# The next chunk's GpSimd rows moved ahead of the sum, the router's weight split ahead of the last finish

### What does this kernel compute?

```python
x = x + layernorm(mix(layernorm(x)))
x = x + layernorm(moe(layernorm(x)))
# in mix, beside the MLP:
hs = layernorm(x, w, b);  z, xb, B, C, dt = split(hs @ W_in)
state = state * dA_t + (dt_t * x_t) B_t          # per head, over the sequence
y_t   = state . C_t + D * xb_t
yg    = y * silu(z);  attn = rmsnorm(yg) * norm_w @ W_out
# in moe: router softmax, top 2 of 8 experts, and a shared expert
```

### What was edited?

In the chunk loop GpSimd makes `xdt` and `xw` of chunk c+1 together (`steps`), after `dx` = D times x and ahead of its wait for VectorE's sum; before, `xdt` stood behind the gate product and `xw` behind the norm's factor. In the last block VectorE makes the low part of the router's weights (`wsh`), the normed rows of turned block 1 and the low parts of turned block 0 ahead of `finish_b` of chunk 2 instead of behind it.

```diff
 # VectorE
                     elif i == NB - 1:
                         normed(0)
+                if i == NB - 1:
+                    dve.wait_ge(wsh_hi, 1)
+                    dve.tensor_tensor(wsh[:, 1], w12_sh[:], wsh[:, 0].bitcast(F32), ALU.subtract).then_inc(wsh_lo, 1)
+                    normed(1)
+                    low(0)
                 finish_b(i, CH - 2)
...
             dve.sem_inc(y_used, 2)
-            dve.wait_ge(wsh_hi, 1)
-            dve.tensor_tensor(wsh[:, 1], w12_sh[:], wsh[:, 0].bitcast(F32), ALU.subtract).then_inc(wsh_lo, 1)
-            normed(1)
-            low(0)
             low_y(NB - 1, CH - 1)
 # GpSimd
                     if c >= 2:
                         finish(c - 2)
+                    if c < CH - 1:
+                        steps(c + 1)
                     pool.wait_ge(dx_ready, i * 4 + c + 1)
                     pool.wait_ge(t2_done, i * 4 + c + 1)
                     pc.link(pool.tensor_tensor(dx[:], t2[:], dx[:], ALU.add))
...
                     pool.tensor_tensor(yg[:], dx[:], sz[:, c, :], ALU.mult).then_inc(yg_ready, 1)
-                    if c < CH - 1:
-                        decayed(c + 1)
-                    else:
+                    if c == CH - 1:
                         finish(c - 1)
                     pool.wait_ge(ssq_ready, i * 4 + c + 1)
...
                     pool.tensor_tensor(rr[:, 3:4], rr[:, 1:2], nhalf[:, 0:1], ALU.pow).then_inc(rr_ready, 1)
-                    if c < CH - 1:
-                        weighted(c + 1)
```

More of the change, by code:

```diff
@@ L978, in low_y, with low @@
                                   ALU.subtract).then_inc(ynl_ready, 1)
+            def low(n):
+                for k in range(KD):
+                    dve.wait_ge(fhi_ready, 2 * n + k + 1)
+                    dve.tensor_tensor(fr[RO[n]][:, 1, k, :], TT[n % 2][k][:, :], fr[RO[n]][:, 0, k, :].bitcast(F32),
+                                      ALU.subtract).then_inc(flo_ready, 1)
             for i in range(NB):
```

### Where does the old version spend its time?

The page is one execution under the profiler, slowest core; times in us unless marked ns, Lnnn a source line. Parts: engine busy times, 40 slices in busy tenths (PEclk is TensorE's granted clock), DMA queues, the critical chain, the costliest instruction groups (busy, mean ns, idle before and its releaser), DMA issues.

```text
span 975.1 us, 14730 instructions
## 1 busy us (share of the span) xinstructions
PE 884.3 (91%) x4944; PEld 697.1 (71%) x4953; DVE 631.5 (65%) x1369; ACT 418.8 (43%) x844; POOL 560.4 (57%) x704
## 2 busy tenths in 40 slices
PE   2889989989989989999999998899979999999970
PEld 1668768868868868867867867678857777777760
DVE  4986866866876875875875885888523333232486
ACT  1752652652652552553552552561113333333265
POOL 2377387387387387387387267302347777777243
PEclk9999999999999998999998998999999999999995
DMA  7000100100100100100000041151423223233576
GB/s 250 1 1 1 44 1 1 44 1 1 44 1 1 44 1 1 44 0 2 1 1 1 1 129 46 66 146 44 160 73 102 102 102 103 102 102 102 200 250 203
DMA packets 42072, 61.42 MB, mean 63 GB/s; under 512 B 4807, under 2 KB 32295, under 8 KB 41759
## 3 DMA queue, kind: packets, MB, share of 16 engines
q1 hardware_dynamic: 32123, 37.22, 11.8%
q0 software_dynamic: 7056, 19.28, 6.1%
q10 hardware_dynamic: 2836, 4.18, 1.4%
HBM read 37.60 MB, written 23.07 MB: 62 GB/s over the span
## 4 chain that ended last, share of the span: by engine, by line
PE 69%; DVE 18%; POOL 5%; issue 3%; ACT 2%; DMA 1%; SPq 0%; DVEq 0%; POOLq 0%; ACTq 0%
PE W L787 9%; PE Y L645 6%; PE W L495 4%; PE W L497 4%; PE W L496 4%; PE Y L840 3%; PE O L840 3%; PE X L488 3%; PE O L732 2%; PE X L632 2%; PE Y L732 2%; PE W L461 2%; DVE g_lo L1068 2%; PE I L756 2%; DVE mid L1046 2%
## 5 line engine op out<-in xcount | busy, mean ns | idle before, releaser
L787 PE MATMUL W<-w_s,he_sh 128*128 x300 | 101.4, 460 | 1.7 <-ACT he_sh L1535 1.7
L1711 POOL DMA_INDIRECT xl<-normed_x,gidx x75 | 73.7, 982 | 31.6 <-issue 21.0
L1046 DVE TENSOR_TENSOR_SCAN mid<-X,ident 128x512 f32<-128x512 f32 x64 | 77.6, 1220 | 19.3 <-PE X L612 17.6
L1725 POOL DMA_INDIRECT routed_y<-ob,sidx x72 | 71.2, 988 | 28.9 <-issue 19.2
L1281 DVE TENSOR_TENSOR he_sh<-he_sh,W 128x176 f32<-128x176 f32 x74 | 25.0, 338 | 89.5 <-ACT he_sh L1526 85.9
L495 PE MATMUL W<-split_h,split_w 128*128 128x512 f32 x176 | 80.8, 459 | 0.9 <-DVE partsT L1038 0.2
L645 PEld LDWEIGHTS Y<-xdt,M 128*128 128x128 f32 x512 | 71.7, 224 | 12.6 <-issue 9.1
L645 PE MATMUL Y<-xdt,M 128*128 128x128 f32 (+1 forms) x512 | 75.5, 310 | 0.1
L1674 POOL TENSOR_TENSOR dx<-t,dx 128x512 f32<-128x512 f32 x32 | 41.4, 1293 | 59.2 <-DVE t L1093 59.2
L1526 ACT ACTIVATE he_sh<-W 128x176 f32<-128x176 f32 x74 | 23.5, 317 | 117.2 <-PE W L787 117.2
L787 PEld LDWEIGHTS W<-w_s,he_sh 128*128 128x128 f32 x300 | 56.6, 190 | 22.2 <-issue 2.4
(11 more groups left out here) (317 smaller groups left out, 2744.6 us busy)
## 6 DMA issues: line engine op xcount, KB each, us to landing
yl<-routed_y SPq DMA_DIRECT2D x32, 256.0 KB, 3.5
xa<-x SPq DMA_DIRECT2D x8, 512.0 KB, 4.0
w_s<-w SPq DMA_DIRECT2D x1, 2816.0 KB, 9.7
mixed_x<-xa SPq DMA_DIRECT2D x5, 512.0 KB, 2.9
xa_rest<-mixed_x SPq DMA_DIRECT2D x5, 512.0 KB, 6.5
shared_y<-yst SPq DMA_DIRECT2D x10, 256.0 KB, 2.1
sl<-shared_y SPq DMA_DIRECT2D x20, 128.0 KB, 3.9
out<-xa_rest SPq DMA_DIRECT2D x20, 128.0 KB, 3.0
```

The costliest lines, as they stand in the source:

```text
L787: mm = pe.matmul(bk[:, 0:w], xT[:, k, :], w12_s[:, k, cols], start=(k == 0), stop=(k == KD - 1))
L1046: dve.tensor_tensor_scan(L[:, h, :], X[(h + 1) % 2][:, :], ident4[:, :, :].rearrange("p c t -> p (c t)"), 0.0, ALU.mult, ALU.add).then_inc ...
L1711: pool.indirect_dma_start(xl[:, n % XL, :], None, xn_dram, column(gidx, min(n, SJ - 1))).then_inc(s_g[n % XL], 16)
L1725: pool.indirect_dma_start(yr_dram, column(sidx, n), ob[:, n % 4, :], None).then_inc(s_sc[n % 4], 16)
```

### What were the times without the change?

| what | value |
|---|---|
| time, median of 3 runs | 972.75 us (969.81 to 973.72) |
| the profiled execution's own time, and its span | 977.22 us, 975.1 us |
| busy: TensorE, VectorE, GpSimd, ScalarE | 884.3, 631.5, 560.4, 418.8 us |
| granted TensorE clock, mean | 0.959 |
| chain that ended last: TensorE, VectorE, GpSimd | 69%, 18%, 5% |
| TensorE idle ahead of `X`<-`xw` (L632), whole kernel | 28.0 us, 8 times |

### What was predicted before the run?

TensorE was taken to bound the chunk loop, except for one stop per block. Some 4 us a block, 32 us in eight, plus about 1.5 us at the end gave 972.75 - 33.5 = 939 us, range 930 to 950 us.

### Did it help?

Faster: a run takes 3.1% less time than it did.

The kernel after takes 941.64 us (median of 4 runs, 940.93 to 944.56) against 973.24 us before (median of 4 runs, 969.81 to 975.01): a ratio of 0.9685, 95% interval 0.9651 to 0.9719, or 31.6 us less. That is inside the forecast range of 930 to 950 us.

The account below looks back on a forecast made before the run.

Parts of the forecast that it names:

- The stop of 3.46 us goes: Chunk 1 of each block: TensorE's 3.46 us wait for GpSimd's weighted rows vanishes, both products fitting into GpSimd's idle time.
- The slow product behind the stop comes back: 1.2 us a block: Chunk 1 on TensorE: the product within the chunk falls from 3.20 to 2.00 us, returning 1.2 us a block.
- Some is returned in chunk 3: 0.6 us: Chunk 2's early products delay GpSimd's sum by up to 1.7 us; TensorE then waits about 0.6 us before chunk 3's transposes.
- The end of the last block: 1.5 us: Kernel's end: TensorE's 2.1 us wait for VectorE's normed rows shrinks, as they are made before the finish; about 1.5 us.
- The way to the other side, GpSimd as the pace: Chunk loop: 24 pairs each delay GpSimd's sum 2.1 us, TensorE waiting; 50 against 28 us saved, about 995 us; slower: 0.02.

### Why was the prediction right, with three terms mis-sized?

The main cause of the measured outcome: the kernel works through eight blocks of four chunks (0 to 3), and once in each block, in chunk 1, TensorE stood still for 3.5 us (28.0 us in all) until GpSimd had made the weighted rows `xw`, and ran at a lower granted clock behind that stop. With the decayed and the weighted rows (`xdt`, `xw`) made in GpSimd's own idle time the wait is gone, and the time fell from 973.24 to 941.64 us. With these two products made early in chunk 0 alone, and VectorE's part of the change as it is (the split of the router's weights, normed rows and low parts ahead of the last finish), the kernel took 939.35 us, so chunk 0 holds all of the loop's gain. With GpSimd's part alone, without VectorE's, it took 944.98 us; of the 3.3 us more, the traces put about 0.65 us down to VectorE's part, and 2.0 us to a later start that the edit does not touch.

- **The stop of 3.46 us goes.** It did, in every block: the trace of after has no wait for `xw` on TensorE. 3.46 us times eight is 27.7 us. The sum in chunk 0 was not delayed: the two products took 2.5 us there, not the 2.1 us of the prediction, as the decayed rows took 1.49 us instead of 1.04, and still fitted into the 2.79 us. The prediction also named the right product: with only the decayed rows moved, the stop stayed at 3.2 us.
- **The slow product behind the stop comes back: 1.2 us a block.** The mechanism was right, the size was not: the term was mis-sized. With the stop filled by three products whose results nothing reads, everything else as before, the kernel took 958.89 us against 975.30 us beside it, which is 16.4 us or 2.05 us a block. That size is rough: the interval of the ratio allows 9 to 20 us, and chunk 1 in the two traces gives 20.0 us. The prediction took its size from one product of one block, and block 5 was a mild one: there chunk 1 took 14.44 us, while the eight blocks of that trace go up to 15.9 us. The clock was low for more than that one product, too: the granted clock over the 4.02 us behind the stop of block 5 was 0.58, and over the 4 us behind the stop it was 0.50 in six of the eight blocks, which is the lower of TensorE's two levels, 1.2 of 2.4 GHz. The Trainium skill ("TensorE: Matmul & The Clock Gate", section "What's actually happening") says that the slow clock is the default and activity releases it; the trace agrees, with 1.00 in the same place once the stop was filled.
- **Some is returned in chunk 3: 0.6 us.** It was mis-sized as well. The early products of chunk 2 did delay the sum, but by more than the prediction's 1.7 us: it started 6.77 us behind chunk 2's first TensorE product instead of 4.43 us, 2.3 us later, as GpSimd also entered that chunk 0.5 us later than before. TensorE waits 1.03 us for the normed chunk `ygn` in chunk 3, and chunk 3 with the start of the next block grew by 1.1 us in all, from 41.74 to 42.86 us. Another 0.44 us is waited for `ygn` in chunk 1, which the prediction left out. So about 1.55 us a block is returned, 12.4 us over eight. With chunks 1 and 2 in the old order chunk 3's stretch is back at 41.74 us, but the 0.4 us in chunk 1 stays, so the early products of chunks 1 and 2 do not make it. The norm's factor of chunk 0 comes no later than before (10.8 us behind that chunk's first TensorE product against 11.1 us); TensorE, with no stop ahead of it, comes sooner.
- **The end of the last block: 1.5 us.** It gave about 0.65 us, by one trace without VectorE's part and one with it, so this term was mis-sized too. The 2.1 us wait for the normed rows went, but the wait for the last normed chunk grew by 1.4 us, from 1.5 us with GpSimd's part alone to 2.9 us: VectorE's split of the weights now runs beside a small step of GpSimd on the way to the norm's factor, and that step took 1.49 instead of 0.19 us. The prediction looked at VectorE's order alone and not at who runs beside it. The Trainium skill ("SBUF — State Buffer", section "Who interferes with whom") has a VectorE `tensor_tensor` with both inputs in SBUF contend with GpSimd's reads; the trace agrees, the step ending with the split at 583.3 us.
- **The way to the other side, GpSimd as the pace.** It came in part. The prediction's way to a slower kernel was that GpSimd becomes the chunk's pace and TensorE waits out the two products in three chunks of every block. GpSimd's share of the chain that ended last went from 5% to 15%, and its chunk 2 takes 9.52 us against 9.35 us of TensorE. But the early products cost TensorE about 1.1 us a block, in chunk 3, and not 2.1 us three times: in chunk 0 they fit into idle time, and chunk 2 takes TensorE as long as before, 9.34 us.

The sum by what was measured: 27.7 for the stop, 16.4 for the clock, 12.4 returned, 0.65 at the end, gives 27.7 + 16.4 - 12.4 + 0.65 = 32.4 us, against 31.6 us measured. The prediction had 8 x (3.46 + 1.2 - 0.6) + 1.5 = 34 us, rounded to 33.5. That the total came out so close is luck: the clock was underestimated by about 7 us and the return by about 8 us, and the two errors cancel. Nor is the clock's term known well enough for an agreement within 1 us to mean much.

Open: with only the decayed rows moved, the clock stayed up behind the stop of 3.2 us in three of eight blocks (1.00) and fell in the others (0.50 to 0.60); why was not tried.

### What carries over to other kernels?

When an engine idles ahead of one wait and is late for another in the same round, work moved into the idle time is free only as long as it fits: here it was free in chunk 0, with 2.79 us of idle time for 2.5 us of work, and cost about 1 us a block where 0.35 us was left. Price a stop of TensorE by the granted clock behind it too, read over all rounds and not over one: here the clock was some 16 us beside 28.0 us of empty time. When a large VectorE operation is moved, look at what GpSimd runs at its new place: here a step of 0.19 us took 1.49 us beside it.

### What did the runs show that was not expected?

The kernel before scatters over 15 us in 13 runs on one chip (964.10 to 979.12 us), and its time goes with the granted clock: 0.974 in the fastest, 0.957 in the slowest. With the stop filled by three products whose results nothing reads, four runs lie within 0.23 us (958.79 to 959.02), and the time is 16.4 us lower by the medians. That points to the clock behind the stops as the source of the scatter. Four runs against thirteen do not settle it, and the kernel after, which has no such stop, still scatters over 3.6 us.
